# First normalisation and modulation on ACT for three of four batches, and a new order of GpSimd's work

## What was changed

For batches 1 to 3, ACT now computes the first normalisation in two passes a tile (subtract the mean, then scale by the inverse root) and the modulation. GpSimd supplies the negated mean. Batch 0 stays on DVE. The exponentials of the routing scores of batch 3 are computed by ACT, those of batch 2 still by GpSimd, in a piece of its own (`power`) in step 38 of the batch. GpSimd's additions of the shared expert's output to x come two steps later (lag 5 in place of 3), and the program has two more steps.

```diff
@@ tables of steps @@
 BACK_THIRD = {**BACK_AT, "n_turn1": 26, "proj1": 28, "stats": 29, "norm": 30, "h2_turn": 34, "gate": 36, "g_turn": 37,
-              "route": 38, "tag": 40, "rank": 40, "send0": 40, "send1": 40, "send2": 41, "send3": 41}
+              "route": 38, "power": 38, "tag": 40, "rank": 40, "send0": 40, "send1": 40, "send2": 41, "send3": 41}
 BACK_NAMES = (..., "gg_turn", "route",
-              "send0", "send1", "send2", "send3", "plan")
+              "send0", "send1", "power", "send2", "send3", "plan")
-LAST = JOBS + NJOBS + 3
+LAST = JOBS + NJOBS + 5
@@ gpsimd @@
             def inverse_root(ln, ready):
 
+                if ln == 0:
+                    G.tensor_scalar(negmean[:, :], mv[:, 0, :, 0], -1.0, None, ALU.mult).then_inc(S["ln1_mean"], 1)
                 link(G.tensor_scalar(veps[:, ln, :], mv[:, ln, :, 1], EPS, None, ALU.add))
                 G.tensor_tensor(rstd[:, ln, :], veps[:, ln, :], neghalf[:, :], ALU.pow).then_inc(ready, 1)
...
-                    if name == "route" and b >= 2:
+                    if name == "power":
                         pool.wait_ge(S["top_ready"], b + 1)
...
+                for n in jobs_at(step, 5):
+                    if shared_half(n) is not None and shared_half(n) % SHARED == SHARED - 1:
+                        i = shared_half(n) // SHARED
+                        pool.wait_ge(S["shared_out"], i + 1)
+                        G.tensor_tensor(x_sb[:, i, :], x_sb[:, i, :], shared_y[:, i % 2, :], ALU.add)\
+                         .then_inc(S["shared_added"], 1)
                 for n in jobs_at(step, 3):
                     j = expert_tile(n)
                     if j is None:
-                        i, half = divmod(shared_half(n), SHARED)
-                        if half == SHARED - 1:
-                            pool.wait_ge(S["shared_out"], i + 1)
-                            G.tensor_tensor(x_sb[:, i, :], x_sb[:, i, :], shared_y[:, i % 2, :], ALU.add)\
-                             .then_inc(S["shared_added"], 1)
                         continue
@@ scalar @@
+                    if (stage, name) == ("front", "norm") and b:
+                        act.wait_ge(S["t_full"], T_TURN["front", "h_turn", b - 1] + 1)
+                        act.wait_ge(S["ln1_mean"], b + 1)
+                        for t in range(TILES):
+                            last = nc.scalar.activation(xn[:, 0, t, :], x_sb[:, TILES * b + t, :], ACT.Identity,
+                                                        bias=negmean[:, t:t + 1])
+                        last.then_inc(S["ln1_centred"], 1)
+                        act.wait_ge(S["ln1_centred"], b)
+                        act.wait_ge(S["ln1_rstd"], b + 1)
+                        for t in range(TILES):
+                            last = nc.scalar.activation(xn[:, 0, t, :], xn[:, 0, t, :], ACT.Identity, scale=rstd[:, 0, t:t + 1])
+                        last.then_inc(S["ln1_xn"], 1)
                     if name == "h_turn":
                         if b:
                             act.wait_ge(S["b_full"], B_TURN["front", "qkv1", b - 1] + 1)
                             act.wait_ge(S["h_ready"], b)
+                            act.wait_ge(S["rope_added"], 4 * b)
+                            act.wait_ge(S["t_full"], T_TURN[key] + 1)
+                            for k in range(KC):
+                                last = nc.scalar.activation(hf[:, k * T:(k + 1) * T], TB[:, k * T:(k + 1) * T], ACT.Identity,
+                                                            bias=modT[:, k, b:b + 1], scale=modT[:, 2 + k, b:b + 1])
+                            last.then_inc(S["t_free"], 1)
...
-                    if name == "route" and b < 2:
+                    if name == "route" and b != B - 2:
                         act.wait_ge(S["top_ready"], b + 1)
@@ vector @@
             def stats(ln, b):
+                if ln == 0 and b:
+                    dve.wait_ge(S["ln1_xn"], b)
...
-                if b >= 2:
+                if b == B - 2:
                     link(VE.tensor_reduce(z[:, :], ex[:, :, :], AX.X, ALU.add))
...
-                    if (stage, name) == ("front", "norm"):
-                        if b:
-                            dve.wait_ge(S["t_full"], T_TURN["front", "h_turn", b - 1] + 1)
+                    if (stage, name, b) == ("front", "norm", 0):
                         normalise(0, b)
...
                     if name == "h_turn":
-                        dve.wait_ge(S["t_full"], T_TURN[key] + 1)
                         if b == 0:
+                            dve.wait_ge(S["t_full"], T_TURN[key] + 1)
                             dve.wait_ge(S["modT_ready"], 2)
-                        else:
-                            dve.wait_ge(S["b_full"], B_TURN["front", "qkv1", b - 1] + 1)
-                            dve.wait_ge(S["rope_added"], 4 * b)
-                        for k in range(KC):
-                            last = VE.tensor_scalar(hf[:, k * T:(k + 1) * T], TB[:, k * T:(k + 1) * T], modT[:, 2 + k, b:b + 1],
-                                                    modT[:, k, b:b + 1], ALU.mult, ALU.add)
-                        last.then_inc(S["t_free"], 1)
+                            for k in range(KC):
+                                last = VE.tensor_scalar(hf[:, k * T:(k + 1) * T], TB[:, k * T:(k + 1) * T],
+                                                        modT[:, 2 + k, b:b + 1], modT[:, k, b:b + 1], ALU.mult, ALU.add)
+                            last.then_inc(S["t_free"], 1)
                         dve.wait_ge(S["h_hi"], b + 1)
                         low(h_p[1][:, :], hf, h_p[0][:, :]).then_inc(S["h_ready"], 1)
```

More of the change, by code:

```diff
@@ L248, in program @@
         z = sb("z", [P, TILES])
+        negmean = sb("negmean", [P, TILES])
         euler = sb("euler", [P, 1])
@@ L326, in program @@
             c_exp c_silu mod_done mod_copied mod_ready modt_full modT_ready wqkv_hi wqkv_ready
-            wproj_hi wproj_ready gate_hi gate_ready part_hi part_ready ln1_var ln1_rstd ln1_xn h_hi
+            wproj_hi wproj_ready gate_hi gate_ready part_hi part_ready ln1_var ln1_rstd ln1_xn ln1_mean ln1_centred h_hi
             h_ready rope_added qk_hi stack0_even stack0_odd stack1_even stack1_odd sq_full sq_free m_hi
@@ L904, in _ @@
                         stats(0, b)
-                    if (stage, name) == ("front", "norm"):
-                        if b:
-                            dve.wait_ge(S["t_full"], T_TURN["front", "h_turn", b - 1] + 1)
+                    if (stage, name, b) == ("front", "norm", 0):
                         normalise(0, b)
+                        first_weights()
+                    if name == "h_turn":
                         if b == 0:
-                            first_weights()
-                    if name == "h_turn":
-                        dve.wait_ge(S["t_full"], T_TURN[key] + 1)
-                        if b == 0:
+                            dve.wait_ge(S["t_full"], T_TURN[key] + 1)
                             dve.wait_ge(S["modT_ready"], 2)
-                        else:
-                            dve.wait_ge(S["b_full"], B_TURN["front", "qkv1", b - 1] + 1)
-                            dve.wait_ge(S["rope_added"], 4 * b)
-                        for k in range(KC):
-                            last = VE.tensor_scalar(hf[:, k * T:(k + 1) * T], TB[:, k * T:(k + 1) * T], modT[:, 2 + k, b:b + 1],
-                                                    modT[:, k, b:b + 1], ALU.mult, ALU.add)
-                        last.then_inc(S["t_free"], 1)
+                            for k in range(KC):
+                                last = VE.tensor_scalar(hf[:, k * T:(k + 1) * T], TB[:, k * T:(k + 1) * T],
+                                                        modT[:, 2 + k, b:b + 1], modT[:, k, b:b + 1], ALU.mult, ALU.add)
+                            last.then_inc(S["t_free"], 1)
                         dve.wait_ge(S["h_hi"], b + 1)
```

## The computation

```python
def layer(x, c, wmod, ...):            # x: 4 batches x 256 tokens x 256 features, float32
    sa, ca, ga, sb, cb, gb = split(silu(c) @ wmod)       # ga, gb kept at least 0.25 in size
    h = layernorm(x) * (1 + ca) + sa                     # the first normalisation and modulation
    x = x + ga * attention(h)                            # 16 heads of 16, rope, causal
    h = layernorm(x) * (1 + cb) + sb
    scores = softmax(h @ gate.T)                         # 8 experts, best 2 of each token
    y = sum over the 2 best e of scores[e] * (silu(h @ w1[e].T) * (h @ w3[e].T)) @ w2[e].T
    y = y + (silu(h @ sw1.T) * (h @ sw3.T)) @ sw2.T      # the shared expert
    return x + gb * y
```

## Where the time went without the edit

| what | value |
|---|---|
| median of three runs | 283.84 us (282.74 to 284.94) |
| the profiled execution's own time | 283.81 us |
| its span in the profile | 281.7 us |
| PE busy | 222.8 us (79%) |
| DVE busy | 195.6 us (69%) |
| ACT busy | 119.6 us (42%) |
| GpSimd (POOL) busy | 79.6 us (28%) |
| granted clock of PE, mean | 0.922 |

### One profiled run, no edit

How to read it: one execution, slowest core, us unless ns; L and a number is a source line. 1 busy time by engine, 2 the same in 40 slices (tenths; PEclk the granted TensorE clock), 3 DMA queues, 4 the chain that set the end, 5 groups by cost and what they waited for, 6 DMA issues and landing times.

```text
span 281.7 us, 5518 instructions
## 1 busy us (share of the span) xinstructions
PE 222.8 (79%) x1709; PEld 182.0 (65%) x1709; DVE 195.6 (69%) x565; ACT 119.6 (42%) x277; POOL 79.6 (28%) x95
## 2 busy tenths in 40 slices
PE   6788676959978997699779879887479999999600
PEld 2352444837856886587647669676369999999500
DVE  7564866675868788857775777878249777675366
ACT  4345622332654363435466662313134655655200
POOL 6121010011100111050100602567602544544572
PEclk9799998797999999969989979999979999999955
DMA  6999823773495005520703560002262334411093
GB/s 191 358 337 337 219 78 112 228 237 131 157 236 174 0 6 148 182 80 2 236 0 108 154 184 2 0 2 96 76 165 60 94 108 127 131 60 37 1 312 134
DMA packets 29973, 37.33 MB, mean 133 GB/s; under 512 B 4068, under 2 KB 24805, under 8 KB 29946
## 3 DMA queue, kind: packets, MB, share of 16 engines
q1 hardware_dynamic: 24234, 28.89, 34.9%
q0 software_dynamic: 1872, 4.23, 4.3%
q10 hardware_dynamic: 3840, 3.86, 4.2%
HBM read 16.60 MB, written 14.86 MB: 112 GB/s over the span
## 4 chain that ended last, share of the span: by engine, by line
PE 43%; DVE 22%; DMA 11%; issue 8%; SPq 6%; POOL 5%; ACT 5%; POOLq 0%; ACTq 0%; DVEq 0%
PE ST L1123 9%; PE A L1123 5%; PE Y L1123 4%; SPq L441 4%; DVE rowmax L897 3%; DMA wstage<-in_w 3%; PE Y L1176 3%; PE TB L1123 3%; PE SQ L1162 2%; DMA rows<-in_wqkv 2%; PE SQ L1325 2%; POOL xs L523 2%; PE ST L1143 2%; PE ST L1092 2%; DMA rows<-ys 2%
## 5 line engine op out<-in xcount | busy, mean ns | idle before, releaser
L897 DVE TENSOR_REDUCE rowmax<-SQ 128x2 f32<-128x256 f32 (+1 forms) x64 | 34.4, 551 | 13.4 <-PE SQ L1162 13.1
L613 ACT ACTIVATE PR<-ST 128x384 f32<-128x384 f32 x64 | 31.1, 491 | 24.8 <-PE ST L1143 24.4
L1162 PE MATMUL SQ<-arena_lo,arena_hi 126*128 126x256 f32 (+1 forms) x128 | 30.2, 323 | 0.0
L566 POOL DMA_INDIRECT ys<-V,target x23 | 22.4, 972 | 26.6 <-DVE target L1075 22.7
L1143 PE MATMUL ST<-arena_hi,arena_lo 128*128 128x256 f32 (+1 forms) x128 | 28.4, 304 | 0.0
L523 POOL DMA_INDIRECT xs<-rows,slot x16 | 17.4, 1088 | 36.1 <-DVE slot L864 32.0
L1158 PE MATMUL SQ<-mask_b,ident_b 128*128 128x256 bf16 x64 | 19.2, 299 | 7.5 <-DVE rowmax L897 4.3
L535 POOL TENSOR_TENSOR ra<-ra,rb 128x256 f32<-128x256 f32 x8 | 7.8, 969 | 60.6 <-DVE rb L942 60.6
L698 ACT ACTIVATE ra<-ST 128x176 f32<-128x176 f32 x39 | 12.4, 317 | 28.4 <-PE ST L1123 28.4
L1162 PEld LDWEIGHTS SQ<-arena_lo,arena_hi 126*128 126x128 f32 x128 | 21.7, 212 | 0.1
L1143 PEld LDWEIGHTS ST<-arena_hi,arena_lo 128*128 128x128 f32 x128 | 20.6, 202 | 1.0
(11 more groups left out here) (266 smaller groups left out, 658.2 us busy)
## 6 DMA issues: line engine op xcount, KB each, us to landing
wstage<-in_w SPq DMA_DIRECT2D x14, 352.0 KB
xs<-gb_bc SPq DMA_DIRECT2D x9, 520.0 KB, 9.3
xs<-gb_bc ACTq DMA_DIRECT2D x7, 520.0 KB, 4.0
PR<-xs SPq DMA_DIRECT2D x19, 130.0 KB, 2.1
arena_hi<-qk_hi SPq DMA_DIRECT2D x16, 128.0 KB, 3.0
arena_lo<-qk_hi SPq DMA_DIRECT2D x16, 128.0 KB, 3.0
spread<-mods SPq DMA_DIRECT2D x4, 384.0 KB, 4.0
wstage<-in_wmod SPq DMA_DIRECT2D x1, 1024.0 KB, 6.9
```

The source lines that it names most:

```text
L566: G.indirect_dma_start(out=ys[:, :], out_offset=bass.IndirectOffsetOnAxis(ap=target[:, j % XR:j % XR + 1], axis=0), in_=yrow[:, j % YR, :] ...
L613: nc.scalar.activation(PR[:, n % PSLOTS, :], ST[n % 2][:, 0:3 * P], ACT.Exp, scale=D ** -0.5)\
L897: VE.tensor_reduce(rowmax[:, t, col:col + 2], src, AX.X, ALU.max).then_inc(S["sq_free"], 1)
L1162: last = M(bk[:, e, 0:(t + 1) * P], unit(0, b, c)[0:Q_ROWS, at + t * P:at + (t + 1) * P], unit(1, b, c)[0:Q_ROWS, at:at + (t + 1) * P], st ...
```

## Measured

Change in run time: +0.83%.

The changed kernel took 285.52 us (median of 20 runs, 283.24 to 288.91) where the kernel before, run beside it, took 282.88 us (median of 20, 280.47 to 285.68). The ratio is 1.0083, with a 95% interval of 1.0056 to 1.0109: slower by 0.8%, about 2.4 us.

The account below looks back on a forecast made before the run. No single bound: an ACT, DVE and DMA relay in the prologue, PE in attention, GpSimd's eight scatters at the hand-over. 283.84 + 1.2 - 1.0 - 2.1 = 281.9, stated as 282.2 us, range 279.6 to 285.0.

Parts of the forecast that it names:

- The prologue: Start of the kernel: batch 1's four passes on ACT, about 1.4 us, delay the cast and relay: plus 1.2 us.
- The late cast: Prologue: ACT's cast of batch 0's turned queries and keys, and the relay behind it, move by 1.2 us.
- The attention: Attention stage: DVE is relieved while ACT holds up exponentials; 0.5 us net for each of batches 2 and 3: minus 1.0.
- The modulation: Attention stage: moving about 1 us off DVE saves little, since DVE still waits in program order for ACT's cast.
- The hand-over: Hand-over to experts: two scatters start early, six wait for batch 3's slots and end near 197.6: minus 2.1 us.
- the two table loads: Hand-over to the experts: ACT pays two table loads of 1.28 us, largely in idle time.
- the forecast 1 us: Hand-over: batch 3's slots come about 1.1 us earlier, since DVE idled 1 us for the power.

Follow-up runs that it names:

- front part of the change alone: Kernel before with only normalisation and modulation of batches 1 to 3 moved to ACT; routing powers, scatters and additions as before: ratio 1.0063 (1.0013 to 1.0113).
- hand-over part of the change alone: Kernel before with only batch 3's exponentials on ACT, batch 2's power as its own piece, additions two steps later: ratio 0.9947 (0.9917 to 0.9976).

## Afterwards

### Why the prediction was wrong

The forecast was 282.2 us, a small gain, as the sum of a loss in the prologue, a gain in the attention and a gain at the hand-over to the experts. Measured were 285.5 us, and the ratio to the kernel before was 1.0083 (1.0056 to 1.0109): a loss in place of a gain.

**The main cause** is what the change puts in front of one cast in the prologue. ACT now runs batch 1's four normalising passes between a 1.90 us fill and the cast of batch 0's turned queries and keys. With these four passes alone back on DVE, and everything else as changed, the ratio fell from 1.0083 to 0.9999 (0.9969 to 1.0029), 2.4 us: the whole loss. Every other piece of the change, good and bad, adds up to nothing. The place of the passes is the likely reason, and it is not shown as firmly: with the same passes right behind the cast the ratio was 1.0037 (1.0001 to 1.0072), and with four more passes ahead of it 1.0135 (1.0089 to 1.0181). Both point the right way, but either interval overlaps that of the changed kernel.

**The prologue, forecast as a loss of 1.2 us.** The late cast came as forecast; the term was too small: 2.4 us by the timed runs, with an interval of about 1.1 us on either side. The passes were costed at 0.37 us apiece, by the mean of a cast of 256 columns with no operand per partition. They took 0.50 us each and 1.75 us as four in a row (23.73 to 25.48), so that the cast came 1.39 us later, counted from ACT's copy of V just ahead of the fill, in place of 1.2 us. The Trainium skill, page "ScalarE: Activation LUTs", section "What ACT_TABLE_LOAD costs", puts an activation with a bias per partition at about 280 ns plus 0.833 ns a column; for 256 columns that makes 493 ns, an estimate by that page, and the trace agrees with 492 to 510 ns. Where the other 1.0 us of the 2.4 us comes from isn't shown; it is within the interval. The delay of the cast isn't handed on one to one either. From V's copy to the first exponential of the attention there were 31.13 us before and 33.02 us after the change, 1.89 us more; with the front part of the change alone, and the cast just as late, there were 31.62 us, 0.49 us more; and with four more passes ahead of the cast, which then comes 2.98 us later than before, 32.77 us, 1.64 us more. The load of the projection weights behind it took 3.05 to 3.19 us on the chain in these three kernels, and 4.01 us before.

**The attention, forecast as a gain of 1.0 us.** This is the step that failed. It counted DVE's freed time (0.73 us of normalising and 0.90 us of waiting for the inverse root in batch 2) as half won for the kernel. With batches 2 and 3 on ACT, batch 1 on DVE and the new hand-over the ratio was 0.9974 (0.9941 to 1.0008); with the new hand-over alone it was 0.9947 (0.9917 to 0.9976). So by these runs moving the two batches gained nothing and may have cost 0.8 us; the intervals overlap, and the size isn't settled. The profiles agree: from the first to the last exponential there were 106.6 us before and 106.6 us with batches 2 and 3 on ACT, though PE's granted clock from 53 to 160 us was 0.93 before and 0.98 there. The timeline of ACT around batch 2's passes shows why nothing came of it. Before:

```profile
56.20 0.87 ACT L613 ACTIVATE PR<-ST 128x384 f32<-128x384 f32 x2
57.57 0.36 ACT L656 CAST m_hi<-TB 8x256 fp32r<-8x256 f32 x1 [0.50 <-PE TB L1383]
58.86 0.49 ACT L613 ACTIVATE PR<-ST 128x384 f32<-128x384 f32 x1 [0.93 <-PE ST L1143]
```

After:

```profile
57.80 0.49 ACT L617 ACTIVATE PR<-ST 128x384 f32<-128x384 f32 x1 [0.28 <-PE ST L1161]
59.58 0.91 ACT L627 ACTIVATE xn<-x_sb,negmean 128x256 f32<-128x256 f32 x2 [1.28 <-POOL negmean L521]
60.67 0.51 ACT L633 ACTIVATE xn<-xn,rstd 128x256 f32<-128x256 f32 x1 [0.19 <-POOL rstd L523]
61.09 0.49 ACT L633 ACTIVATE xn<-xn,rstd 128x256 f32<-128x256 f32 x1
61.49 0.76 ACT L712 CAST arena_hi<-wstage 128x704 fp32r<-128x704 f32 x1
62.16 0.86 ACT L617 ACTIVATE PR<-ST 128x384 f32<-128x384 f32 x2
```

The wait for GpSimd went over to ACT together with the work: 1.28 us of idle time for the negated mean and 0.19 us for the root, then the passes, and no exponential starts between 57.80 and 62.16 us. The Trainium skill, page "PSUM — Partial Sum Buffer", section "Engine vs sequencer instructions", states that ScalarE's queue is strictly first in, first out; the trace agrees, as the exponentials stay behind the waiting pass. PE pays. In the list of its waits from 52 to 160 us (tile written, what it waited for; us in total, times, longest) the scores `ST` wait for ACT's exponentials `PR`. In the kernel before:

```profile
PE TB L1251 <- DVE rows L764: 3.2, 2, 1.6
...
PE ST L1092 <- ACT PR L613: 1.6, 2, 1.3
```

In the kernel with batches 2 and 3 on ACT and batch 1 on DVE:

```profile
PE ST L1117 <- ACT PR L617: 3.8, 3, 1.7
PE TB L1276 <- DVE rows L789: 3.2, 2, 1.6
...
PE ST L1117 <- DMA arena_hi<-m_lo: 2.2, 2, 1.8
```

That is 2.2 us more waiting for ACT, and 2.2 us for a transfer that the list of the kernel before doesn't have (with the hand-over part alone it had 1.1 us); ACT's cast `m_hi`, which that transfer needs, started at 57.57 us before and behind the passes, at 60.50 us, here. The wait for DVE's rows is unchanged at 3.2 us: DVE's relief did not shorten the largest wait that PE has on DVE.

**The modulation, forecast to save little.** That held, as far as its duration goes: two passes on ACT took 1.02 us together where DVE took 1.00 us. Moving batch 1's modulation back to DVE as well brought the ratio from 0.9999 to 0.9974; the intervals overlap, so a cost isn't shown.

**The hand-over, forecast as a gain of 2.1 us.** The mechanism held. With the hand-over part of the change alone the ratio was 0.9947 (0.9917 to 0.9976), a gain of 1.5 us, and the last scatter started 1.83 us earlier. As forecast, two scatters went early and the other six waited for batch 3's slots. The claim that the two table loads fall largely in idle time held only for the first. The second stands in front of the next gated product, which DVE needs before it can form batch 3's slots. The timeline of ACT in the changed kernel:

```profile
188.78 0.19 ACT L697 ACTIVATION_READ_ACCUMULATOR ex<-sco,ntop 128x1 f32 x1
188.98 1.28 ACT L720 ACT_TABLE_LOAD   x1
190.28 0.32 ACT L720 ACTIVATE ra<-ST 128x176 f32<-128x176 f32 x1
```

and of DVE behind it, which had been done with its earlier work at 189.72 us and in whose order the reciprocal of batch 3's routing comes after that product:

```profile
190.63 0.34 DVE L1064 TENSOR_TENSOR rb<-ra,ST 128x176 f32<-128x176 f32 x1 [0.90 <-ACT ra L720]
...
191.56 0.15 DVE L864 RECIPROCAL rz<-z 128x2 f32<-128x2 f32 x1
```

DVE waits 0.90 us for the product behind the reload. Before, it waited 0.98 us for GpSimd's power near the same place:

```profile
189.05 0.17 DVE L839 TENSOR_REDUCE z<-ex 128x2 f32<-128x16 f32 x1 [0.98 <-POOL ex L543]
```

One wait took the other's place, so batch 3's slots did not gain the forecast 1 us at this point. The timed gain, 1.5 us with an interval of about 0.8 us on either side, does not exclude the 2.1 us.

**The sum.** By the runs: plus 2.4 us for batch 1's passes, minus 1.5 us for the hand-over, and what is left for batch 1's modulation and batches 2 and 3 is 2.4 - 2.4 + 1.5 = 1.5 us, a loss where 1.0 us of gain had been forecast. This sum is not confirmed by the run of the front part alone (ratio 1.0063, 1.0013 to 1.0113): it lost 1.8 us where the sum asks for 2.4 + 1.5 = 3.9 us, and the interval ends at 3.2 us. So the parts don't add up exactly, and a term got as the difference of two ratios is known to about 1.2 us on either side. What holds without the sum is that the whole loss goes with batch 1's four passes, and that no run shows a gain from batches 2 and 3.

### What to carry to other kernels

Before work is moved to a less busy engine, look at what stands right behind its new place in that engine's order: a busy share of 42% says nothing about an instruction on the longest chain that starts 0.27 us after its engine's work before it. A wait moves with the work: if the new engine feeds the bottleneck, the 1.5 us that it now sits idle there can use up what the old one was relieved of. Here the same passes put behind the urgent cast won back 1.3 us of the 2.4 us, with an interval as wide as the gain. And a change that bundles several moves should be timed in its parts, as here the hand-over alone gains 0.5% and the bundle loses 0.8%.

### What was not expected of the hardware

A reload of ACT's table took 1.28 us, and the next activation started 0.02 us after it (188.98 to 190.26, then 190.28). The Trainium skill, page "ScalarE: Activation LUTs", section "What ACT_TABLE_LOAD costs", adds a drain of about 1.38 us to each switch; in this trace none is seen, and the load itself began 0.01 us after the last read of the accumulator ended (188.97). The measurement decides.

The granted clock of PE early in the kernel differed widely between profiles although PE's work there was the same. From 12 to 16 us it was 0.59 in the changed kernel, 0.65 with the front part of the change alone and 0.50 with the four more passes. In the five kernels without passes ahead of the cast it was 0.90 to 1.00 (0.94 in the kernel before, 1.00 with the passes behind the cast). Here 1.00 is 2.4 GHz and 0.50 is 1.2 GHz. A matmul of 512 columns at that place took 0.63 us in the changed kernel and 0.39 to 0.40 us with the passes behind the cast. In the changed kernel PE waited 1.81 us for a load of modulation weights just before, which had taken 5.2 us to land in place of 4.1 us, and V's second copy came 0.67 us later than before (21.66 against 20.99). With the four more passes the clock was low with a wait of only 0.89 us, and with the hand-over part alone it was 1.00 after one of 1.36 us, so this wait alone doesn't settle it. Time stamps of two profiles can thus differ by 0.7 to 1.5 us before the changed instructions are reached, and the costs were taken from the timed runs and from differences within a profile where that was possible. All three profiles with passes ahead of the cast have the low early clock and none of the other five has it, though the passes stand behind 16 us. With one profile of each kernel it stays open whether that is chance or a part of the cost of 2.4 us that the late cast doesn't explain.
